# Scores ahead of the last product of a pair, and an earlier unpack of a 4-bit block

### What is the reference?

```python
def attention(latents, context, Wq, Wk, Wv, Wo):      # 8 batches, 128 + 128 tokens, 512 features
    hidden = concatenate([context, latents], axis=1)
    q, k, v = latents @ Wq.T, hidden @ Wk.T, hidden @ Wv.T   # 16 query heads, 4 kv heads, 96 each
    attn = softmax(einsum('bkgqd,bksd->bkgqs', q, k) / sqrt(96))
    return einsum('bkgqs,bksd->bkgqd', attn, v).reshape(...) @ Wo.T

# W[k,n] = scales[g_idx[k],n] * (w4[k,n] - (z4[g_idx[k],n] + 1)), 4-bit w4 and z4 packed 8 to a word
x = x + tanh(g_xattn[0]) * attention(layernorm(x), ctx, Wq, Wk, Wv, Wo)
h = layernorm(x)
x = x + tanh(g_ffn[0]) * ((silu(h @ Wg) * (h @ Wu)) @ Wd)    # 1376 inner features
```

### Which lines change?

Two steps of the list of the first three pairs move, on every engine. S8 and E8 are taken before D7, with O7 between them; D0 is taken between V2 and V3. The ring's order is the same. The prologue's and the last pair's lists stay.

```diff
 PAIR_STEPS = """
-    V0 V1 R1 L V2 V3 A
-    P0 Q2.0 S2 D0 O0 E2 R2 Q2.1
+    V0 V1 R1 L V2 D0 V3 A
+    P0 Q2.0 S2 O0 E2 R2 Q2.1
     P1 Q2.2 S3 D1 O1 E3 Y0 R3
     P2 Q3.0 Q3.1 S4 D2 O2 E4 Y1 R4
     P3 Q3.2 H0 S5 D3 O3 E5 Y2 R5
     P4 H1 H2 S6 H3 D4 O4 E6 Y3 R6
     P5 Q0.0 Q0.1 S7 D5 O5 E7 Y4 R7 Q0.2
-    P6 K0 K1 D6 K2 O6 P7 Y5 O7 D7 S8 Y6 Q1.0 E8 Q1.1 Y7 R8 Q1.2 S9 E9""".split()
+    P6 K0 K1 D6 K2 O6 P7 Y5 S8 O7 E8 D7 Y6 Q1.0 Q1.1 Y7 R8 Q1.2 S9 E9""".split()
```

### What does the profiler show before the change?

One profiled execution on the slowest core, in us unless ns is written; L12 is line 12 of the kernel. 1 busy time (PEld: TensorE's weight loads), 2 busy tenths in 40 slices (PEclk: granted clock), 3 DMA queues, 4 the chain that ended last, 5 costly groups with the idle time before them and its releaser, 6 DMA issues.

```text
span 554.2 us, 8459 instructions
## 1 busy us (share of the span) xinstructions
PE 539.1 (97%) x3111; PEld 469.3 (85%) x3111; DVE 357.7 (65%) x701; ACT 265.4 (48%) x712; POOL 136.9 (25%) x199
## 2 busy tenths in 40 slices
PE   8988999999999999999999999999999999999997
PEld 7887988888988888988888988888888878888885
DVE  5875799977799976789966699768443423110112
ACT  3565377653477653477653486566243221111110
POOL 1010365542365542354531352310000000000000
PEclk9999999999999999999999999999999999999999
DMA  8986737876767876766653893531743102100001
GB/s 232 271 318 281 277 128 235 286 241 194 260 210 241 273 243 179 245 177 224 216 164 116 292 302 100 155 102 58 228 114 105 33 1 86 67 0 1 0 1 76
DMA packets 42454, 93.30 MB, mean 168 GB/s; under 512 B 4840, under 2 KB 15098, under 8 KB 41902
## 3 DMA queue, kind: packets, MB, share of 16 engines
q1 hardware_dynamic: 32510, 53.83, 30.1%
q10 hardware_dynamic: 6048, 22.02, 13.2%
q0 software_dynamic: 3856, 16.91, 9.2%
HBM read 73.75 MB, written 19.07 MB: 167 GB/s over the span
## 4 chain that ended last, share of the span: by engine, by line
PE 81%; DVE 10%; ACT 6%; DMA 2%; issue 1%; SPq 0%; ACTq 0%; DVEq 0%
PE ps_ring L1072 20%; PE ps_ring L1043 12%; PE ps_scores L1043 10%; PE ps_ring L1180 9%; PE ps_ring L1167 7%; PE ps_scores L1147 7%; PE ps_pt L1220 5%; PE ps_ring L1220 5%; PE ps_pt L1155 3%; ACT probs L663 2%; DVE pT L957 1%; PE ps_ring L1126 1%; DMA wo_scratch<-woT 1%; DMA xin<-in_ctx_dram 1%; ACT oT L652 1%; DVE negmax L907 1%
## 5 line engine op out<-in xcount | busy, mean ns | idle before, releaser
L533 POOL TENSOR_SCALAR probs<-probs,rsums 128x256 f32<-128x256 f32 x128 | 61.2, 493 | 97.9 <-DVE rsums L912 64.5
L1072 PE MATMUL ps_ring<-hT,wqT 128*128 128x256 f32 x576 | 76.9, 286 | 0.1
L1072 PEld LDWEIGHTS ps_ring<-hT,wqT 128*128 128x128 f32 x576 | 72.2, 191 | 1.9 <-DVE kT L768 0.6
L1180 PE MATMUL ps_ring<-woT,oT 128*128 128x512 f32 x288 | 71.4, 392 | 0.0
L1043 PE MATMUL ps_ring<-x2T,wgu 128*128 128x512 f32 (+1 forms) x288 | 68.0, 390 | 0.1
L554 POOL TENSOR_TENSOR dq_q<-dq_q,dq_t 128x688 f32<-128x688 f32 (+2 forms) x27 | 40.9, 1513 | 103.3 <-DVE dq_q L829 103.3
L1180 PEld LDWEIGHTS ps_ring<-woT,oT 128*128 128x128 f32 x288 | 53.4, 188 | 11.8
L1043 PEld LDWEIGHTS ps_ring<-x2T,wgu 128*128 128x128 f32 (+1 forms) x288 | 53.1, 186 | 11.9 <-DVE x2T L835 0.2
L663 ACT ACTIVATE probs<-ps_scores,negmax 128x256 f32<-128x256 f32 x128 | 58.3, 468 | 6.6 <-DVE negmax L907 6.4
L1043 PE MATMUL ps_scores<-x2T,wgu 128*128 128x512 f32 (+1 forms) x240 | 56.4, 390 | 0.0
L1167 PE MATMUL ps_ring<-pT,v_sb 128*96 128x512 f32 x192 | 50.3, 397 | 4.5 <-DVE pT L957 4.5
(11 more groups left out here) (117 smaller groups left out, 924.9 us busy)
## 6 DMA issues: line engine op xcount, KB each, us to landing
woT<-wo_scratch ACTq DMA_DIRECT2D x42, 512.0 KB, 4.6
wo_scratch<-woT SPq DMA_DIRECT2D x4, 1536.0 KB, 6.3
wgu_scratch<-dq_q SPq DMA_DIRECT2D x16, 344.0 KB, 4.4
st_gu<-wgu_scratch SPq DMA_DIRECT2D x20, 256.0 KB, 4.3
wo_raw<-in_L_xattn_Wo_dram SPq DMA_DIRECT2D x1, 3072.0 KB, 18.9
dq_q<-_L_ffn_gate_qweight_dram SPq DMA_DIRECT2D x8, 344.0 KB, 5.9
dq_q<-in_L_ffn_up_qweight_dram SPq DMA_DIRECT2D x8, 344.0 KB, 4.9
dq_q<-_L_ffn_down_qweight_dram SPq DMA_DIRECT2D x10, 256.0 KB, 3.5
```

What stands on the lines that cost most here:

```text
L533: op = nc.gpsimd.tensor_scalar(probs[:, u % 2, h], probs[:, u % 2, h], rsums[:, u % 2, h:h + 1], 1.0, ALU.mult, ALU.mult)
L1072: op = nc.tensor.matmul(dst, stationary(a, c), moving(b, c), start=(c == 0 and n == 0), stop=(c == DC - 1 and n == len(PASSES) - 1))
L1180: op = nc.tensor.matmul(bank, oT[:, u % 2, pa, j], woT[u // 2 % 2][:, j, pb], start=(j == 0 and n == 0), stop=(j == QT - 1 and n == len(PA ...
```

### What were the times without the change?

| what | value |
|---|---|
| profiled execution, its time / its span | 556.05 us / 554.2 us |
| TensorE busy | 539.1 us, 97% of the span |
| VectorE / ScalarE / GpSimd busy | 65% / 48% / 25% |
| chain that ended last | PE 81%, DVE 10%, ACT 6%, DMA 2% |
| TensorE's wait at L1167 for pT | 4.5 us in 8 times |
| scores of a unit (L1147, 12 matmuls, in the chain) | 1.43 us |
| an unpack: L825, L829, L818 | 0.57, 0.88, 0.15 us |
| split of V2 (L768) in the first pair | 62.48 us, for 0.55 us |
| apply of the layer norm (L756, two) | 0.99 us |
| wait for pT ahead of O1 in the first two pairs | 0.44 and 0.43 us |

### What did the forecast say?

TensorE was taken as the bound where the change acts. Terms of -2.3 to -3.1 and +1.7 to +2.5 us were summed to about -0.9, giving 555.9 us, range 554.2 to 557.6.

### Did it help?

The edit cost 0.64% of the run time.

The changed kernel takes 559.27 us (median of 6 runs, 558.71 to 561.12) beside 556.11 us of the kernel before (6 runs): a ratio of 1.0064, interval 1.0046 to 1.0082. The medians differ by 3.2 us, and the ratio stands for 3.6: it is slower, and clear of the noise. The profiled execution takes 558.8 us with a span of 557.0 us.

A forecast was written before the change was run, and what follows sets the result against it.

The forecast's parts named there:

- The gain from the scores: Ahead of O7 in the first three pairs: S8 in front removes TensorE's waits, 2.3 us, up to 3.1 with refills.
- No gain ahead of the next such product (O1): Ahead of O1: TensorE's 0.44 us wait does not hang on the unpack; VectorE itself idled 0.62 us for ScalarE's query split.
- The price in the first pair: First pair: VectorE stops for D0's gather and O0 starts late; loses 1.7 us, up to 2.5 if landing is seen late.
- The landing: First pair's gather on its way to VectorE: issued at 58.0 us, lands 7.6 us later, at 65.6.
- The apply: Layer norm's apply on VectorE, after V3 in the first pair: 0.9 us of about 3.1 between landing and O0.
- The stop: TensorE ahead of the first pair's O0: start at 68.7 instead of 67.02 us, counted as a loss of 1.7 us.
- nothing later absorbs a loss: Behind the first pair's O0: the loss of 1.7 us, up to 2.5, stays, as all that follows is chained to TensorE.
- No price in the second and third pair: Pairs two and three: the unpack fits nearly into an idle second of VectorE before V3 and costs nothing.
- The strongest way to the other side: Gather seen 1.2 us later still, after the issue's end, only bare idle won: near 557.6 us; slower given 0.12.

### Why was the prediction wrong?

The forecast was 555.9 us (554.2 to 557.6), 0.9 us less than the 556.8 us that the kernel before was then known to take: a gain of about 3 us from the scores less about 2 us for the early unpack. Measured were 559.27 us beside 556.11. The gain was nearly right, and the price of the unpack was about 6 us (559.27 less the 553.18 us of the scores edit alone; 5.6 us with each set against the kernel before beside it). The forecast's terms, -2.3 to -3.1 and +1.7 to +2.5, have their middle at -0.6 and not at -0.9; next to the miss that is small.

**The main cause.** In the first pair the unpack of the first weight block (D0), moved ahead of the split of the last value projection (V3), stands in VectorE's order before its gather has landed. VectorE stops for 3.42 us; V3's split, the layer norm's apply and the low part of the first probabilities (P0) queue up behind it, and TensorE, which bounds the kernel, stands 3.83 us ahead of the first product of probabilities and values (O0). With the unpack put back in the first pair alone the kernel took 554.32 us, about 5 us less than the whole change (4.5 with each set against the kernel before beside it) and below the kernel before (555.62 us).

**The gain from the scores** was said to be 2.3 to 3.1 us, by covering three stops of 0.84, 0.84 and 0.66 us. It held: with this edit alone the kernel took 553.18 us, 2.4 us less than the kernel before beside it. From the first pair's last transposes of probabilities (P7) to the last scores of its list (S9) the time fell from 15.24 us (121.55 to 136.79) to 14.19 us (125.91 to 140.10), 1.05 us for a stop of 0.84: the refill behind a stop counts too.

**No gain ahead of the next such product (O1)** was forecast, since VectorE there waits for ScalarE and not for its own unpack. That held: with the whole change the second pair's O1 still waits 0.44 us, as before, though the unpack is gone from in front of it.

**The price in the first pair** was the wrong term: 1.7 to 2.5 us, measured 4.9 (from the start of the scores S2, just ahead of O0, to the start of O2 17.31 us before and 22.20 after). Of these 4.9, 4.0 are O0's later start after S2 and 0.9 the clock behind it. Three steps of the term failed.
- The landing was set against TensorE's work as one trace of the kernel before had it, at 65.6 us with O0 due at 67.02. With the whole change the gather went out at 58.51 and not 58.0 and VectorE went on at 66.41, 0.8 us later than assumed, while O0 was due 0.5 us earlier, at 66.49. In the trace that was read TensorE had just lost about 1 us at the lower clock: after a stop of 2.27 us the granted clock was 0.59 from 51.95 to 56.00 us, where the trace of the changed kernel has 1.00 behind the same stop. So the gather's lead on TensorE looked longer than it is at full clock.
- The apply was priced at 0.9 us, its time where nothing ran on GpSimd. But the unpack's end is what starts GpSimd's rescale, and the move puts that rescale under the apply: it took 2.01 us. With the rescale held back until the apply was done, all applies took 0.53 to 0.55 us each, the stop shrank from 3.83 to 2.72 us, and the kernel took 556.25 us. The Trainium skill, on the page "SBUF — State Buffer", section "Who interferes with whom", says that VectorE's `tensor_scalar` can enter a mode using a port pair that it shares with GpSimd, and that whichever of the two is issued first keeps the pair until its instruction ends. The trace agrees: the rescales began at 67.37, 151.25 and 234.36 us, and the first apply of each pair, begun 0.36, 0.26 and 0.06 us after them, took 1.55, 1.73 and 1.54 us instead of 0.54 and ended 0.3 us after the rescale's end, with less than its own 0.54 us left to do then. The first two rescales kept their length (1.62 and 1.69 us, 1.66 before). No run tests the ports themselves; that the rescale is the cause is shown by holding it back.
- The stop was counted at its own length. Behind it the granted clock averaged 0.61 until the next transposes (P1), mostly the lower level of 1.2 GHz, and O0 to P1 took 4.40 us where 2.82 were needed. With 30 identity transposes filling the same stop, the clock stayed at 1.00, the stretch took 2.86 us, and the kernel took 557.90 us, 1.4 us less than the whole change (0.9 with each set against the kernel before beside it). Part of the slow stretch was won back at once: O1 behind it had no wait, where it had one of 0.44 us before. The forecast had said that nothing later absorbs a loss.

**No price in the second and third pair** was forecast, the unpack fitting nearly into an idle second of VectorE. The unpack did fit, but the held-up apply behind it did not: O0 there waits 0.67 and 0.28 us, and these stops vanish when the rescale is held back. They come to about 0.95 us, and the medians differ by 1.1 between the unpack late in the first pair only (554.32 us) and late in all (553.18 us).

The strongest way to the other side was named as a late gather, with 557.6 us. A late gather it was, but the rescale under the apply and the clock, neither of which the forecast had, took the time beyond that.

### What carries over to other kernels?

When an operation is moved forward on one engine, ask two questions of its neighbours: has its input landed by then in every repetition, the first above all, where a producer has no lead yet; and what does its earlier end set off on another engine, and beside which instruction will that then run. A duration read from a trace holds only for the company the instruction had there, and the lead of one engine on another only for the clock that the bounding engine had there. And a stop of the bounding engine can cost more than its length, as the clock behind it may fall.

### What did the runs show of the hardware that was not expected?

- VectorE's apply (128x512, float32, in place in SBUF) took 0.54 us alone and 1.54 to 1.73 us when begun just after GpSimd's rescale, which itself was not slowed. In the kernel before, the same rescale ran from 70.25 us beside VectorE's splits of the first O0 (L921, L922: PSUM and SBUF inputs), and these took their usual 0.89 us for three and 0.55 us.
- The length of a stop did not decide alone whether TensorE's clock fell behind it. After the stop of 3.83 us it fell, to an average of 0.61 over the next 4.40 us; after one of 2.72 us, with the rescale held back until the apply was done, it stayed at 1.00 in the profiled execution. But behind the stop of 2.27 us ahead of the first pair, which all six profiled executions have, it fell in two, that of the kernel before (0.59 from 51.95 to 56.00 us) and that with the unpack put back in the first pair (0.68 from 52.24 to 56.00), and stayed at 1.00 in the other four. Where it fell, the way from that stop's end to P0 took 11.3 us, and elsewhere 10.2 to 10.4. So single executions of one kernel can differ by about 1 us there.
- The first gather took 7.9 us from issue to landing (7.6 before), the second, 4.6 us later, 5.2 us.
